# Own keys' exponentials from row maxima, with a reordered tail of the first stage

**Trace summary.** How to read it: one execution, slowest core, us unless ns; L and a number is a source line. 1 busy time by engine, 2 the same in 40 slices (tenths; PEclk the granted TensorE clock), 3 DMA queues, 4 the chain that set the end, 5 groups by cost and what they waited for, 6 DMA issues and landing times. The chain is left out here.

```text
span 657.2 us, 23570 instructions; the slowest of 8 cores (653.0 to 657.2 us)
## 1 busy us (share of the span) xinstructions
PE 614.9 (94%) x9729; PEld 558.1 (85%) x9729; DVE 479.3 (73%) x1010; ACT 392.9 (60%) x902; POOL 361.5 (55%) x565
## 2 busy tenths in 40 slices
PE   2899999999999999999999999998786899999996
PEld 2789899999999999999999999987684788888876
DVE  2557766776767677676777776759668999898866
ACT  2677676677676766676867767653552353535441
POOL 5564654644765546556656564426018767776442
PEclk9999999999999999999999999999899989999999
DMA  7252222322223221222221221000076334242000
GB/s 184 48 133 70 71 76 70 95 84 71 77 51 102 76 70 45 70 53 61 52 69 46 54 52 46 13 8 2 2 206 212 129 118 172 81 150 95 1 1 17
DMA packets 42538, 49.84 MB, mean 76 GB/s; under 512 B 24184, under 2 KB 27964, under 8 KB 42432
## 3 DMA queue, kind: packets, MB, share of 16 engines
q1 hardware_dynamic: 42432, 48.33, 26.5%
HBM read 45.94 MB, written 0.33 MB: 70 GB/s over the span
## 5 line engine op out<-in xcount | busy, mean ns | idle before, releaser
L558 ACT ACTIVATE xa_probs<-xa_score,xa_neg_max 128x257 f32<-128x257 f32 x256 | 107.9, 476 | 80.6 <-DVE xa_neg_max L724 80.3
L395 POOL TENSOR_TENSOR xa_ctx_lo<-xa_ctx_ring,xa_ctx_hi 128x516 fp32r<-128x516 f32 x64 | 83.0, 1298 | 97.3 <-ACT xa_ctx_hi L532 97.3
L724 DVE TENSOR_REDUCE xa_neg_max<-xa_score 128x2 f32<-128x514 f32 x128 | 87.7, 686 | 11.5 <-PE xa_score L1060 11.1
L1034 PE MATMUL xa_kbank<-xa_ctx_hi,xa_wk_hi 128*128 128x258 f32 x256 | 79.8, 312 | 2.8 <-DVE xa_kT_lo L719 1.2
L719 DVE SCALAR_TENSOR_TENSOR xa_kT_lo<-xa_kbank,xa_bk,xa_kT_hi 128x258 fp32r<-128x258 f32 x128 | 61.4, 480 | 24.7 <-ACT xa_kT_hi L545 24.6
L1034 PE MATMUL xa_kbank<-xa_ctx_hi,xa_wk_lo 128*128 128x258 f32 x256 | 72.8, 284 | 0.0
L1034 PE MATMUL xa_kbank<-xa_ctx_lo,xa_wk_hi 128*128 128x258 f32 x256 | 72.6, 284 | 0.0
L1047 PE MATMUL xa_vbank<-xa_wv_hi,xa_ctx_hi 128*128 128x256 f32 x256 | 71.9, 281 | 0.0
L1047 PE MATMUL xa_vbank<-xa_wv_hi,xa_ctx_lo 128*128 128x256 f32 x256 | 71.8, 281 | 0.0
L1047 PE MATMUL xa_vbank<-xa_wv_lo,xa_ctx_hi 128*128 128x256 f32 x256 | 71.7, 280 | 0.0
L728 DVE COPY xa_probsT<-xa_score 128x512 f32<-128x512 f32 x64 | 44.3, 692 | 32.5 <-PE xa_score L1069 32.4
(11 more groups left out here) (371 smaller groups left out, 1846.7 us busy)
## 6 DMA issues: line engine op xcount, KB each, us to landing
xa_ctx_ring<-in_ctxT SPq DMA_DIRECT2D x64, 258.0 KB, 3.0
mo_wv_raw<-in_mo_wv SPq DMA_DIRECT2D x16, 512.0 KB, 4.5
mo_wo_raw<-in_mo_wo SPq DMA_DIRECT2D x16, 512.0 KB, 4.6
xa_o_rows<-xa_o_part SPq DMA_DIRECT2D x248, 8.0 KB, 1.8
xa_v_last_rows<-v_last_dram SPq DMA_DIRECT2D x64, 34.0 KB
mo_wqk_raw<-in_mo_wqk SPq DMA_DIRECT2D x4, 512.0 KB, 5.0
mo_wv_raw<-in_ff_w SPq DMA_DIRECT2D x4, 512.0 KB, 4.1
x<-in_x SPq DMA_DIRECT2D x14, 128.0 KB, 2.7
```

The source lines that it names most:

```text
L395: nc.gpsimd.tensor_tensor(ctx_lo[:, n % CTX_PARTS], ctx_ring[:, n % BPT], ctx_hi[:, n % CTX_PARTS].bitcast(F32), ALU.subtract).then_inc(ct ...
L558: nc.scalar.activation(probs[:, n % 2, gr], score[:, gr, 0:KEYS], ACT.Exp, bias=neg_max[:, gr:gr + 1]).then_inc(probs_ready, 1)
L724: nc.vector.tensor_reduce(neg_max[:, 2 * c:2 * c + 2], score[:, 2 * c:2 * c + 2, 0:KEYS], AX_X, ALU.max, negate=True).then_inc(max_ready, 1)
L1034: ins = nc.tensor.matmul(kbank[c][:, 0:KEY_COLS], w[:, d, feats], part[:, n % CTX_PARTS, d], start=(k == 0), stop=(k == 5))
```

**Starting point.**

- time, median of 3 runs: 661.36 us (659.61 to 676.3)
- the profiled execution's own time: 658.96 us
- its span, slowest core: 657.2 us (cores 653.0 to 657.2)
- busy: PE, PEld, DVE, ACT, POOL: 614.9, 558.1, 479.3, 392.9, 361.5 us
- granted TensorE clock by core: 0.988 to 0.999 of full speed

**Task.**

```python
def softmax_kernel(data, proj, is_query):      # per head, 16 heads of 16
    data_n = data * d ** (-0.25)
    dd = jnp.einsum('bhnd,md->bhnm', data_n, proj)          # 64 features
    diag = 0.5 * jnp.sum(data_n * data_n, axis=-1, keepdims=True)
    stab = jnp.max(dd, axis=-1, keepdims=True) if is_query else jnp.max(dd)
    return ratio * (jnp.exp(dd - diag - stab) + KERNEL_EPS)  # 1e-4
qf = softmax_kernel(q, proj, is_query=True)
kf = softmax_kernel(k, proj, is_query=False)
k_sum = jnp.sum(kf, axis=-2)
d_inv = 1.0 / jnp.einsum('bhnm,bhm->bhn', qf, k_sum)
context = jnp.einsum('bhnm,bhnd->bhmd', kf, v)
out = jnp.einsum('bhnm,bhmd,bhn->bhnd', qf, context, d_inv)
```

**Patch.** Own keys' exponentials are taken straight from the dots in PSUM with each row's own maximum (kept negated) as bias, with no key logs. What is missing, exp(row maximum - half norm - global maximum), is one factor per token and head; it is found once the global maximum is known (`find_key_args`, `scale_keys`), multiplied with the batch mask (`scale_cols`), and the values are spread with it. The added 1e-4 becomes two matmuls a context of a constant tile with values spread without the factor (`part_values`). Key squares go from GpSimd to ScalarE, and the last step for the global maximum from VectorE to ScalarE. The order of the tail changes on all engines: own values 0 and keys of both tiles are projected early, own queries late; the last batch's value sums and weighing come ahead of other work; queries follow the keys and the maximum. Query dots of tile o now lie in the banks of that tile's key dots. The core of the diff:

```diff
...
-        last_turn, last_area = by_chunk(score[:, 3]), by_chunk(vbank)
-        own_area = [[by_chunk(score[:, 1]), by_chunk(score[:, 2])], [by_chunk(ptrans), by_chunk(vbank)]]
+        last_turn, last_area = by_chunk(vbank), by_chunk(vbank)
+        own_area = [[by_chunk(score[:, 1]), by_chunk(ptrans)], [by_chunk(ptrans), by_chunk(vbank)]]
         own_dots = [score[:, 2 * i:2 * i + 2].rearrange("p a c -> p (a c)") for i in range(2)]
-        norm_area = [kbank[0][:, 0:2 * HEADS], ptrans[:, 0:2 * HEADS]]
+        norm_area = [ptrans[:, DIM:DIM + OWN * HEADS] for _ in range(2)]
+        own_v_area = [vbank[:, DIM:2 * DIM], ptrans[:, 0:DIM]]
         own_q_area = [[vbank[:, :], ptrans[:, :]], [score[:, 2], score[:, 3]]]
...
-            def spread_values(o):
+            def part_values(o):
 
                 wide = [P, HEADS, BPT, VALUE_COLS]
                 pool.wait_ge(own_v_copied, o + 1)
+                nc.gpsimd.tensor_tensor(v_apart[o], g.v_all[:, o].unsqueeze(2).to_broadcast(wide),
+                                        g.la_batch_cols[:, :].unsqueeze(1).unsqueeze(3).to_broadcast(wide), ALU.mult).then_inc(own_v_parted, 1)
+
+            def scale_cols():
+
+                wide = [P, OWN, HEADS, BPT]
+                pool.wait_ge(key_scale_ready, 1)
+                nc.gpsimd.tensor_tensor(key_cols[:, :, :, :], key_scale[:, :, :].unsqueeze(3).to_broadcast(wide),
+                                        g.la_batch_cols[:, :].unsqueeze(1).unsqueeze(1).to_broadcast(wide), ALU.mult).then_inc(key_cols_ready, 1)
+
+            def spread_values(o):
+
+                wide = [P, HEADS, BPT, VALUE_COLS]
+                pool.wait_ge(key_cols_ready, 1)
                 nc.gpsimd.tensor_tensor(v_batch[o], g.v_all[:, o].unsqueeze(2).to_broadcast(wide),
-                                        g.la_batch_cols[:, :].unsqueeze(1).unsqueeze(3).to_broadcast(wide), ALU.mult).then_inc(own_v_spread, 1)
+                                        key_cols[:, o].unsqueeze(3).to_broadcast(wide), ALU.mult).then_inc(own_v_spread, 1)
 
             nc.gpsimd.memset(lk_proj[:, :], 0.0).then_inc(lk_zeroed, 1)
             nc.gpsimd.memset(g.v_all[:, :, :, :], 1.0).then_inc(v_ones_set, 1)
             nc.gpsimd.memset(own_context[1], 0.0).then_inc(contexts_zeroed, 1)
+            nc.gpsimd.memset(eps[:, :], FEAT_EPS).then_inc(eps_set, 1)
...
             pool.wait_ge(xn_ready, TILES)
             nc.gpsimd.tensor_tensor(g.x[:, x_slot(TILES - 1)], g.x[:, x_slot(TILES - 1)], bo_rows[:, :], ALU.add).then_inc(x_biased, 1)
+            weigh_last(BATCHES - 1)
             refine_rstd(TILES, slice(TILES - 1 + EARLY, TILES + EARLY), norm_kinds(TILES - 1))
-            weigh_last(BATCHES - 1)
-            split_own(0, 0)
-            square_own(0, 0)
+            for o in range(OWN):
+                split_own(o, 0)
+            pool.wait_ge(yn_ready, TILES)
             pool.wait_ge(o_ready, BATCHES)
+            for o in range(OWN):
+                part_values(o)
             nc.gpsimd.memset(own_context[0], 0.0).then_inc(contexts_zeroed, 1)
-            split_own(0, 1)
-            square_own(0, 1)
-            spread_values(0)
-            split_own(1, 0)
-            square_own(1, 0)
-            split_own(1, 1)
-            square_own(1, 1)
-            spread_values(1)
+            for o in range(OWN):
+                split_own(o, 1)
+                square_own(o, 1)
+            scale_cols()
+            for o in range(OWN):
+                spread_values(o)
             for o in range(OWN):
                 nc.gpsimd.tensor_tensor(g.x[:, o], g.x[:, o], g.la_bo_rows[:, :], ALU.add).then_inc(own_x_biased, 1)
 
...
+            def square_keys(o):
+                act.wait_ge(own_rounded[0], o + 1)
+                if o == 1:
+                    act.wait_ge(o_ready, BATCHES)
+                nc.scalar.activation(own_sq[o][:, 0], own_whole[o][0], ACT.Square).then_inc(own_squared[0], 1)
+
+            def keep_key_max():
+
+                act.wait_ge(k_max_spread, 1)
+                nc.scalar.activation(g.neg_k_max[:, :], spread_max, ACT.Copy).then_inc(k_max_negated, 1)
+
+            def scale_keys():
+
+                act.wait_ge(k_max_negated, 1)
+                act.wait_ge(key_args_ready, OWN)
+                nc.scalar.activation(key_scale[:, :, :], key_args[:, :, :], ACT.Exp, bias=g.neg_k_max[:, :]).then_inc(key_scale_ready, 1)
+
             def query_exps(o):
-                act.wait_ge(own_logs_ready[1], o + 1)
+                act.wait_ge(own_logs_ready, o + 1)
...
             def key_exps(o):
-                act.wait_ge(own_logs_ready[0], o + 1)
+                act.wait_ge(own_k_max_ready, o + 1)
                 for half in range(2):
-                    nc.scalar.activation(halves(g.k_logs, o, half), halves(g.k_logs, o, half), ACT.Exp, bias=g.neg_k_max[:, :]).then_inc(own_exps_ready, 1)
+                    nc.scalar.activation(halves(g.k_logs, o, half), own_dots[o][:, half * 512:(half + 1) * 512], ACT.Exp, bias=g.k_max_all[:, o:o + 1]).then_inc(own_exps_ready, 1)
 
             def keep_context(o, half):
 
...
             project_own(0, 0)
             act.wait_ge(o_selected, 1)
             nc.scalar.activation(oT[:, 0], kbank[0][:, 0:P], ACT.Identity, bias=bv[:, 0:1]).then_inc(oT_copied, 1)
-            project_own(0, 1)
+            project_own(1, 0)
             copy_turned(last_turn, yn_turned, TILES - 1, ynT, ynT_copied)
+            for o in range(OWN):
+                square_keys(o)
             round_lk(TILES - 2)
-            project_own(1, 0)
-            copy_turned(tile_area[0], yn_turned, TILES, ynT, ynT_copied)
-            project_own(1, 1)
+            copy_turned(last_turn, yn_turned, TILES, ynT, ynT_copied)
             act.wait_ge(lk_projected, other(TILES - 1) + 1)
             for c in range(CH):
                 nc.scalar.activation(last_hi[:, c], last_area[:, c], ACT.Identity, bias=lk_b[:, c:c + 1]).then_inc(last_lk_rounded, 1)
+            key_exps(0)
+            project_own(0, 1)
+            project_own(1, 1)
+            keep_key_max()
+            scale_keys()
+            key_exps(1)
             query_exps(0)
             copy_own_q(0, 0)
             copy_own_q(0, 1)
-            act.wait_ge(k_max_negated, 1)
-            key_exps(0)
-            key_exps(1)
             keep_context(0, 0)
+            keep_context(0, 1)
             query_exps(1)
-            keep_context(0, 1)
+            copy_own_q(1, 0)
             keep_context(1, 0)
-            copy_own_q(1, 0)
             copy_own_q(1, 1)
             keep_context(1, 1)
             copy_own_oT(0)
...
             def own_key_max(o):
+
                 dve.wait_ge(own_dots_ready[0], o + 1)
-                nc.vector.tensor_reduce(g.k_max_all[:, o:o + 1], own_dots[0], AX_X, ALU.max).then_inc(own_k_max_ready, 1)
-
-            def own_key_logs(o):
-                dve.wait_ge(norms_copied, o + 1)
-                nc.vector.tensor_tensor(by_head(g.k_logs[:, o]), by_head(own_dots[0]),
-                                        half_norms[:, o, 0:HEADS].unsqueeze(2).to_broadcast([P, HEADS, FEATS]), ALU.subtract).then_inc(own_logs_ready[0], 1)
+                nc.vector.tensor_reduce(g.k_max_all[:, o:o + 1], own_dots[o], AX_X, ALU.max, negate=True).then_inc(own_k_max_ready, 1)
+
+            def find_key_args(o):
+
+                dve.wait_ge(norms_copied[0], 1)
+                dve.wait_ge(own_k_max_ready, o + 1)
+                nc.vector.tensor_scalar(key_args[:, o], key_norms[:, o], -1.0, g.k_max_all[:, o:o + 1], ALU.mult, ALU.subtract).then_inc(key_args_ready, 1)
 
...
             find_moments([TILES - 1 + EARLY], norm_kinds(TILES - 1), stats_count(TILES - 1))
             invert_sums(BATCHES - 2)
             divide(BATCHES - 2)
-            reduce_dots(TILES - 3)
+            copy_own_v(0)
+            reduce_half(TILES - 3, 0)
             copy_probsT(BATCHES - 1)
+            reduce_half(TILES - 3, 1)
             sum_heads(BATCHES - 1)
             invert_sums(BATCHES - 1)
             divide(BATCHES - 1)
-            normalize_y(TILES - 2)
             dve.wait_ge(o_selected, 1)
             nc.vector.tensor_scalar(oT[:, 1], kbank[1][:, 0:P], bv[:, 1:2], None, ALU.add).then_inc(oT_last_copied, 1)
-            own_key_max(0)
+            normalize_y(TILES - 2)
             add_out(TILES - 1)
             dve.wait_ge(x_updated, TILES)
             nc.vector.bn_stats(stats[:, TILES - 1 + Y_SLOT, 1], g.x[:, x_slot(TILES - 1)]).then_inc(last_stats, 1)
-            copy_own_v(0)
             refine_last()
-            copy_norms(0)
             dve.wait_ge(yn_turned, TILES - 1)
             normalize(TILES - 1, TILES - 1 + Y_SLOT, 1, yn, yn_ready)
+            split_lk(TILES - 2)
+            copy_norms(0)
+            copy_own_v(1)
+            own_key_max(0)
+            reduce_dots(TILES - 2)
+            find_key_args(0)
+            split_last_lk()
+            own_key_max(1)
+            find_key_args(1)
```

(145 more changed lines are left out.)

35 lines of the change are left out of this document (14 added, 21 removed).

**Predicted.** VectorE was taken to bound the first stage's tail, some 30 us; 3.8 us removed and sums 1.2 us earlier make 5.0, of which 3 to 4 are lost, so attention starts 1 to 2 us earlier: 659.0 us, 655.5 to 662.0.

**After the run.** The edit hardly moved the run time (+0.48%).

The changed kernel takes 661.71 us (median of 20 runs) where the kernel before takes 659.58 us beside it; the ratio is 1.0048, 95% interval 1.0032 to 1.0063, so it is slower by 2.1 to 4.2 us. The profiled execution took 663.21 us, its slowest core 661.4 us.

The account below looks back on a forecast made before the run.

Parts of the forecast that it names:

- VectorE is relieved, and the sums come earlier: First stage's tail: 3.8 us of key logs and additions leave VectorE; last head sum about 1.2 us earlier; together 5.0 us.
- I estimate that 3 to 4 us of the 5.0 are lost so: Tail: late queries, values, added matmuls and ScalarE's order eat most; maximum some 3.7 us earlier, attention 1 to 2 us.
- the contexts' additional matmuls: Contexts in the tail: they get additional matmuls, one of the named losses within 3 to 4 us; no size of its own.
- ScalarE's second query exponentials behind two context copies: ScalarE in the tail: takes these exponentials after two context copies, a loss within the 3 to 4 us; no own size.
- late values and queries behind the maximum: Tail: attention left waiting, 4.1 us for values against 2 us gained at the maximum, 663.5 us; no chance of its own.
- The stages behind shift as they are: Stages after the first stage's tail: they only move with the attention's start, otherwise unchanged; no size given.

**Why the prediction was wrong.**

The prediction said 659.0 us, a gain of some 2 us on the 661.36 us (median of three runs) it started from; the kernel lost 3.2 us by its ratio to the kernel before beside it (1.0048). That the measured 661.71 us still lies in the stated range of 655.5 to 662.0 is luck: the kernel before takes 659.58 us by twenty runs, 1.8 us less than the prediction's base.

The main cause is two costs on TensorE's own queue in the tail. The first is the constant's matmuls into the four contexts: without them the attention of the own tiles starts at 30.68 us instead of 32.47 us after the last row maximum of the loop (from which all stage times here are counted, as means over the eight cores), and the next stage 1.13 us earlier. The second is a stop of 0.4 to 1.3 us, mean 0.83, inside the second tile's attention, since 32 added instructions moved the border of a 256-instruction block there; with the border moved away the next stage starts 1.08 us earlier. With both away, the rest of the change left in, the kernel takes 0.9995 times the kernel before (0.9978 to 1.0013), and the next stage starts 39.92 us after that maximum (39.82 before, 41.92 after). That kernel leaves the constant's share out of the contexts, so it shows the price and is no remedy. What each cost takes by itself rests on the stage times of one profiled execution on eight cores; the ratios with one cost away, 1.0040 and 1.0035, lie inside the interval of the changed kernel's (1.0032 to 1.0063).

- **VectorE is relieved, and the sums come earlier: right.** It lost the key logs and the additions. The head sum of the last batch comes 3.94 us after the loop's last row maximum where it took 5.27, 1.3 us earlier (1.2 predicted), and the maximum is found 4.75 us earlier (3.7 predicted).
- **"I estimate that 3 to 4 us of the 5.0 are lost so": this step failed.** Six were lost: the attention starts 1.07 us later, not 1 to 2 us earlier. By the first context only 0.3 us of the maximum's 4.75 were left. 1.6 us of them went up to the maximum's turn: TensorE stood before the first tile's query dots for 1.3 us until GpSimd had split the queries, and VectorE idled 2.0 us. The other 2.8 us went between the turn and the first context (6.2 us where it took 3.4): TensorE stood 1.4 us (1.2 on one core) for the second tile's key exponentials, which need only the row maxima but stand behind the global one in ScalarE's order, and the second tile's query dots and the first tile's turns now come after that. This is read from the trace; no run moved these exponentials.
- **The missing term: the contexts' additional matmuls.** The prediction named them and gave them no time. At a granted clock of 1.00 they take the interval between two contexts from about 0.5 to 0.95 us, at 0.50 (1.2 GHz) from 0.96 to 1.87 us. By the means over the cores the first costs 0.8 us, the second and the fourth 0.5 us each, and the third nothing, since TensorE waits there anyway: 1.8 us together, in a run in which more cores had the higher clock; on cores with the same mean clock of 0.87 it is 1.4 us, and in the run with both costs away, most of whose cores had 0.74, 1.2 us. An addition of 0.4 us that VectorE no longer makes was replaced by about as much work on the queue that the attention hangs on.
- **ScalarE's second query exponentials behind two context copies: seen, but not the price.** They do start 1.9 us after their logs allow it. With them put first, the attention moved by 0.4 us and the next stage by 0.8 us, because TensorE is busy with the contexts until then.
- **The rival, late values and queries behind the maximum: half right.** It had the attention wait for the spreading of values. In the trace the spreading ends 1.9 us ahead of the contexts that need it. The late queries did cost, as said above, though the maximum had gained more than twice the 2 us that the rival gave it.
- **"The stages behind shift as they are": failed by the stop**, of which the prediction had nothing. Shifting the border by 64 instructions took it away on seven cores of eight; adding 32 instructions to the unchanged kernel made one of 0.8 to 1.8 us in the same place and cost it 0.36% (0.03% to 0.70%).
- **The clock took part.** From 457 to 470 us the mean granted clock was 0.87 or more on seven cores before and 0.79 on one; it was 0.87 on four and 0.74 on four after. Cores with 0.87 or more began the attention at 31.29 us on the mean before and at 31.97 us after, those with 0.74 at 32.98 us. So some 0.4 of the 1.07 us of loss up to the attention can be put down to the clock, an estimate from these rows; no run took it alone. In the kernel without either cost the clock was 0.74 on seven of eight, and it still drew level.

The profiled tail accounts for 2.1 us of the 3.2 us of the ratio, at the lower end of its interval (2.1 to 4.2 us); the ratios of single runs are no finer than that. How much the change would gain if the queries weren't late is open: the run that projected them ahead of the last tile's dots brought the maximum's turn 1.2 us earlier and then lost 1.7 us to a VectorE addition that met GpSimd's spreading of the values.

**What to carry to other kernels.**

Work taken from a busy engine is paid for in the queue that it moves to: price the new matmuls (here 0.5 us a context) in the stretch where that queue is the chain, and leave out the places where it waits anyway. Time freed on VectorE pays only if nothing behind it needs what was moved later; follow the new inputs to the point where old and new chain meet. And when a dense run of tiny matmuls stops for a microsecond with nothing to wait for, count the instructions to it from the start, look for an instruction load some 2 us ahead of its end, and shift the stream before blaming the change.

**What the runs showed of the hardware.**

- TensorE's instructions come in loads of 16 KB, 256 instructions. Where it stopped at the border, it went on 2.2 to 2.9 us after the load began, while the 256 instructions of the attention issue in 1.5 us. Whether the stop shows goes with the lead of the load: with the border 64 instructions earlier in the attention, in two runs, there was none on the 12 cores whose load began 2.3 to 3.0 us ahead of the attention, and one of 0.25 to 1.08 us on the 4 whose load began at most 1.0 us ahead.
- A satisfied wait costs TensorE's queue about 0.1 us an instruction: 96 of them ran from 4.6 to 14.7 us and pushed the first matmul from 12.0 to 15.1 us, while 64 fitted into the idle start.
- A small VectorE addition with both inputs in SBUF ran 1.91 us instead of 0.23 us beside a GpSimd operation of 2.05 us, and ended with it. In the changed kernel the second tile's addition took 0.42 to 1.12 us in the same way, where it took 0.16 us before. The Trainium skill, "SBUF — State Buffer", section "SBUF: two separate sides", states that VectorE and GpSimd share a pair of ports by an exclusive lock held for the whole instruction, and names operations with two SBUF inputs; by that rule, the trace agrees.
